# Node norm, edge counts and neighbour aggregation of a graph kernel merged into one first stage

### Which function is being tuned?

```python
n   = layernorm(x)
deg = count of edges per dst, plus 1 (self loop)
agg = sum over edges and self loops of n[src] * deg[src]**-0.5 * deg[dst]**-0.5   # graph branch
gnn = agg @ W                                                                    # 768 x 768
att = linear_attention(n, w_qkv)            # 12 heads, elu + 1 on queries and keys
x   = x + (gnn + b) + (att @ w_proj + b_proj)
```

### What was edited?

One stage, `counts_aggregate_stage`, runs first and replaces node norm, counts and aggregation. The node norm's statistics move from VectorE to ScalarE, and the node transposes go between passes 3, 4 and 5. The self loop is added by a matmul into the counts' banks; degree sum and far mask are made by ScalarE straight from PSUM (the mask has the other sign). Counts are placed as int16 at once. Nodes are scaled by the inverse root degree and split into two parts during passes 6 to 9. The aggregation goes by block of columns in three fp32r passes, its counts split in a ring of four. The logit weights are folded in the output projection, loaded by GpSimd. Linear attention reads the normalised nodes from another buffer.

```diff
+    SCALE_AT, TURN_AT, SPLIT_AT, RING = 1, 3, 6, 4
 # VectorE, per pass: rows_out(t) with its three operations goes
                 for g in range(PASSES):
                     with dve.Fori(0, groups) as i:
                         make(g, first, i)
                     if g >= 1:
-                        rows_out(g - 1)
+                        inverse(g - 1)
+                def counts_low(n):
+                    dve.wait_ge(c_high, n + 1)
+                    nc.vector.tensor_tensor(clo[:, n % RING, :], whole[:, n % TILES, cols(n // TILES)],
+                                            chi[:, n % RING, :].bitcast(F32), ALU.subtract).then_inc(c_split, 1)
 # TensorE, per pass
                     for c in range(CH):
+                        low, high = max(NT * g, CW * c), min(NT * (g + 1), CW * (c + 1))
+                        if low < high:
+                            nc.tensor.matmul(ps[0:NT, b + c, low - CW * c:high - CW * c], one[:], one[:, low - NT * g:high - NT * g], ...)
                         mm = nc.tensor.matmul(ps[0:NT, b + c, 0:CW], zero[:], idx[:, cols(c)], start=False, stop=True, ...)
                     mm.then_inc(fin, 1)
                     if g >= 1:
                         transposes(g - 1)
+                    if TURN_AT <= g < TURN_AT + FC // 2:
+                        turn_nodes(2 * (g - TURN_AT))
+                        turn_nodes(2 * (g - TURN_AT) + 1)
 # TensorE, aggregation
-                for f in range(FC):
-                    for t in range(TILES):
-                        for c in range(CH):
-                            mm = nc.tensor.matmul(ps[:, 3 * (f % 2) + c, 0:CW], k.x_node[:, t, P * f:P * f + P],
-                                                  k.counts[:, t, cols(c)], start=(t == 0), stop=(t == TILES - 1))
+                for c in range(CH):
+                    for t in range(TILES):
+                        n = c * TILES + t
+                        pe.wait_ge(c_split, n + 1)
+                        for f in range(FC):
+                            u = FC * c + f
+                            mm = three_passes(nc, ps[:, u % 8, 0:CW], (xhi[:, t, P * f:P * f + P], xlo[:, t, P * f:P * f + P]),
+                                              (chi[:, n % RING, :], clo[:, n % RING, :]), t == 0, t == TILES - 1)
 # ScalarE, per pass
                 for t in range(PASSES):
                     act.wait_ge(fin, t + 1)
+                    nc.scalar.activation(st[:, t % 2, :]..., banks, ACT.Copy, accum_out=dinv[:, t:t + 1]).then_inc(staged, 1)
+                    act.wait_ge(staged, t + 1)
+                    nc.scalar.activation(dinv[:, t:t + 1], dinv[:, t:t + 1], ACT.Sqrt).then_inc(deg_root, 1)
+                    nc.scalar.activation(far[:, t % 2, :]..., banks, ACT.Relu, scale=BIG, bias=big[:]).then_inc(far_made, 1)
                     if t >= 1:
                         place(t - 1)
+                    if TURN_AT <= t < TURN_AT + FC // 2:
+                        place_nodes(2 * (t - TURN_AT))
+                        place_nodes(2 * (t - TURN_AT) + 1)
+                    if SCALE_AT <= t < SCALE_AT + 2:
+                        nodes_normed(range(5 * (t - SCALE_AT), 5 * (t - SCALE_AT) + 5))
+                    if t >= SPLIT_AT:
+                        nodes_scaled(split_in[t - SPLIT_AT])
 # output projection, VectorE
         def chunk_out(dve, o, banks, done, out):
+            for u in range(3 * o, min(3 * o + 3, FOLDS)):
+                fold(dve, u)
             dve.wait_ge(done, o + 1)
 # order of the stages
-            norm_nodes_stage(k, a["x"])
+            counts_aggregate_stage(k, a["x"], a["src"], a["dst"], a["dst_groups"])
             linear_attention_stage(k, a["L0_kv"], a["L0_q"], rows)
-                counts_stage(k, a["src"], a["dst"], a["dst_groups"])
-                aggregate_stage(k, a["L1_W1"], a["L1_att1"], 4, 512, a["L1_W2"], a["L1_att2"])
-            mix_project_stage(k, a["L0_out"], a["L0_bias"], a["xT"])
+            mix_project_stage(k, a["L0_out"], a["L0_bias"], a["xT"], a["L1_W1"], a["L1_att1"], 4, 512, a["L1_W2"], a["L1_att2"])
```

More of the change, by code:

```diff
@@ L419, in counts_stage @@
     hot, free = [k.sem(f"onehot_made{g}") for g in range(PASSES)], [k.sem(f"onehot_free{g}") for g in range(PASSES)]
-    fin, staged, diag, summed = k.sem("counts_done"), k.sem("counts_staged"), k.sem("counts_diag"), k.sem("counts_summed")
+    fin, staged, far_made = k.sem("counts_done"), k.sem("counts_staged"), k.sem("far_made")
     turned, placed, far_out = k.sem("counts_turned"), k.sem("counts_placed"), [k.sem(f"far_stored{h}") for h in range(2)]
+    padded, kept, loops = k.sem("counts_padded"), k.sem("counts_kept"), k.sem("self_loops")
+    loaded = [k.sem(f"x_loaded{g}") for g in range(2)]
+    total, less, spread, var, rooted, scaled, normed = (k.sem(f"ln0_{n}") for n in (
+        "total", "less", "spread", "var", "root", "scaled", "normed"))
+    deg_root, deg_inv, x_high, x_low = (k.sem(f"deg_{n}") for n in ("root", "inverse", "x_high", "x_low"))
+    c_high, c_split, c_used, done, out = (k.sem(f"agg_{n}") for n in ("c_high", "c_split", "c_used", "done", "out"))
+    dg, rowd, rows_out, row_pad = (k.sem(f"agg_{n}") for n in ("diag", "row", "row_out", "row_pad"))
     with ExitStack() as ctx:
@@ L434, in counts_stage @@
         zero = k.sb("zero_weights", [NT, NT], F16, ctx=ctx)
-        hs = k.sb("hot_src", [NT, U, TP], F16, ctx=ctx)
+        one = k.sb("unit_weights", [NT, NT], F16, ctx=ctx)
+        shared = k.sb("hot_src", [P, U * TP], F16, ctx=ctx)
+        hs = shared[0:NT].rearrange("p (u n) -> p u n", u=U)
+        dg_sb = shared[0:NT, 0:2 * T].bitcast(F32).rearrange("p (t n) -> p t n", t=TILES)
+        dinvb = shared[:, 2 * TP:4 * TP].bitcast(F32)
         hd = k.sb("hot_dst", [NT, U, NT], F16, ctx=ctx)
@@ L458, in _ @@
                                allow_small_or_imprecise_dtypes=True).then_inc(row, 1)
+                nc.gpsimd.memset(big[:], -BIG).then_inc(loops, 1)
+                nc.gpsimd.tensor_copy(one[:], k.ident[0:NT, 0:NT]).then_inc(loops, 1)
+                pool.wait_ge(total, TILES)
+                nc.gpsimd.tensor_scalar(nmean[:], sums[:, 0, :], -1.0 / D, None, ALU.mult).then_inc(less, 1)
+                pool.wait_ge(spread, TILES)
+                nc.gpsimd.tensor_scalar(rstd[:], sums[:, 1, :], 1.0 / D, EPS, ALU.mult, ALU.add).then_inc(var, 1)
+                for t in range(TILES):
+                    pool.wait_ge(x_high, t + 1)
+                    nc.gpsimd.tensor_tensor(xlo[:, t, :], k.x_node[:, t, :], xhi[:, t, :].bitcast(F32), ALU.subtract).then_inc(x_low, 1)
             @block.vector
@@ L503, in make, with inverse @@
                                                 None, ALU.is_equal).then_inc(hot[g], 1)
[L505 to L514, removed]
+                def inverse(t):
+                    dve.wait_ge(deg_root, t + 1)
+                    nc.vector.reciprocal(dinv[:, t:t + 1], dinv[:, t:t + 1]).then_inc(deg_inv, 1)
                 for g in range(PASSES):
@@ new lines, in sums_out @@
+                def sums_out(u):
+                    f, c = u % FC, u // FC
+                    dve.wait_ge(done, u + 1)
+                    nc.vector.tensor_tensor(k.nT[:, f, cols(c)], ps[:, u % 8, 0:CW], dinvb[:, cols(c)], ALU.mult).then_inc(out, 1)
+                for n in range(RING):
+                    counts_low(n)
+                inverse(PASSES - 1)
+                nc.vector.memset(dinvb[:, T:TP], 0.0).then_inc(row_pad, 1)
+                dve.wait_ge(deg_inv, TILES)
+                for t in range(TILES):
+                    nc.vector.tensor_scalar(dg_sb[:, t, :], k.ident[0:NT, 0:NT], dinv[:, t:t + 1], None, ALU.mult).then_inc(dg, 1)
@@ L525, in _ @@
+                dve.wait_ge(row_pad, 1)
+                for n in range(RING, UNITS):
+                    counts_low(n)
+                    if n % TILES == 2 and n > TILES:
+                        if n < 2 * TILES:
+                            dve.wait_ge(rows_out, 3)
+                        for f in range(FC):
+                            sums_out(FC * (n // TILES - 1) + f)
+                for f in range(FC):
+                    sums_out(FC * (CH - 1) + f)
             @block.tensor
             def _(pe):
+                fills = 0
@@ L535, in transposes, with turn_nodes @@
                                                      st[:, t % 2, tile_cols(s)], k.ident[0:NT, 0:NT])
                         mm.then_inc(turned, 1)
+                        fills += 1
+                def turn_nodes(c):
+                    nonlocal fills
+                    pe.wait_ge(normed, TILES)
+                    for q in range(3):
+                        pe.wait_ge(placed, fills - 1)
+                        for t in range(4 * q, min(4 * q + 4, TILES)):
+                            mm = nc.tensor.transpose(ps[:, 6 + fills % 2, NT * (t % 4):NT * (t % 4) + NT],
+                                                     k.x_node[:, t, P * c:P * c + P], k.ident[0:NT, 0:NT])
```

(143 more changed lines are left out.)

211 lines of the change are left out of this document (77 added, 134 removed).

### What did one profiled run look like?

How to read it: one execution, slowest core, us unless ns; L and a number is a source line. 1 busy time by engine, 2 the same in 40 slices (tenths; PEclk the granted TensorE clock), 3 DMA queues, 4 the chain that set the end, 5 groups by cost and what they waited for, 6 DMA issues and landing times. The chain is left out here.

```text
span 3007.3 us, 33710 instructions
## 1 busy us (share of the span) xinstructions
PE 2587.1 (86%) x12123; PEld 2115.7 (70%) x12123; DVE 1629.0 (54%) x2516; ACT 943.3 (31%) x1337; POOL 386.4 (13%) x371
## 2 busy tenths in 40 slices
PE   4998787989949957999999997999699496998994
PEld 3996454569729945976667766999699253976883
DVE  4338886641438865113233955888411844426995
ACT  3100013020117723210122235777311312215881
POOL 0000000000030030000000005888100310030003
PEclk9999898999869978997989998999899698799996
DMA  4400002530059962100112545333421200136996
GB/s 140 169 16 11 4 21 90 163 121 11 1 146 423 422 219 80 32 22 13 40 51 82 173 131 149 103 104 106 145 69 39 72 0 22 43 103 278 418 418 212
DMA packets 122506, 365.52 MB, mean 122 GB/s; under 512 B 44008, under 2 KB 56193, under 8 KB 112093
## 3 DMA queue, kind: packets, MB, share of 16 engines
q1 hardware_dynamic: 86060, 277.93, 26.5%
q10 hardware_dynamic: 18400, 55.09, 5.1%
q0 software_dynamic: 17920, 30.81, 3.8%
HBM read 269.03 MB, written 94.67 MB: 121 GB/s over the span
## 5 line engine op out<-in xcount | busy, mean ns | idle before, releaser
L1250 PE MATMUL ps<-g_p_hi,g_h 125*128 125x418 f32 x960 | 269.8, 360 | 22.2 <-DMA g_h<-h_projected 18.3
L1250 PEld LDWEIGHTS ps<-g_p_hi,g_h 125*128 125x128 f32 x960 | 183.1, 191 | 27.8 <-DMA g_h<-h_projected 18.7
L1250 PE MATMUL ps<-g_p_lo,g_h 125*128 125x418 f32 x480 | 171.3, 357 | 0.0
L1250 PE MATMUL ps<-e_wh,e_xh 128*128 128x384 f32 (+1 forms) x456 | 167.6, 368 | 0.3 <-DVE e_wl L1408 0.3
L1250 PE MATMUL ps<-e_wl,e_xh 128*128 128x384 f32 (+1 forms) x456 | 162.9, 357 | 0.0
L1250 PE MATMUL ps<-e_wh,e_xl 128*128 128x384 f32 (+1 forms) x456 | 162.8, 357 | 0.0
L1612 DVE TENSOR_TENSOR e_wl<-e_w,e_wh 128x1536 fp32r<-128x1536 f32 x84 | 145.0, 1752 | 11.2 <-ACT e_wh L1561 10.8
L2638 PE MATMUL ps<-g_p,normed 125*128 125x418 f32 x360 | 129.5, 521 | 17.4 <-DVE g_p L2751 17.4
L1408 DVE TENSOR_TENSOR e_wl<-e_w,e_wh 128x2304 fp32r<-128x2304 f32 x48 | 122.7, 2558 | 35.6 <-ACT e_wh L1372 35.6
L1250 PE MATMUL ps<-w_hi,h_hi 128*125 128x384 f32 (+1 forms) x320 | 110.8, 346 | 27.1 <-DVE w_lo L2914 16.5
L558 PE MATMUL ps<-hot_src,hot_dst 125*125 125x418 f16 x588 | 125.8, 370 | 3.3 <-DVE hot_dst L502 3.2
(11 more groups left out here) (519 smaller groups left out, 6254.7 us busy)
## 6 DMA issues: line engine op xcount, KB each, us to landing
e_w<-in_L_experts SPq DMA_DIRECT2D x84, 768.0 KB, 10.4
e_w<-in_L_experts SPq DMA_DIRECT2D x48, 1152.0 KB, 9.9
e_x<-expert_rows SPq DMA_DIRECT2D x52, 384.0 KB, 11.2
expert_rows<-e_y ACTq DMA_DIRECT2D x52, 384.0 KB, 7.0
h_projected<-gp_h ACTq DMA_DIRECT2D x40, 448.0 KB
g_h<-h_projected SPq DMA_DIRECT2D x20, 896.0 KB
expert_rows<-la_zeros ACTq DMA_DIRECT2D x9, 1536.0 KB
wa_w<-in_L_W SPq DMA_DIRECT2D x16, 768.0 KB, 4.4
```

The lines of the kernel that those rows point to most:

```text
L1250: mm = nc.tensor.matmul(out, lhs[a], rhs[b], start=(start and m == 0), stop=(stop and m == 2))
```

### How fast was the old version?

| | before |
|---|---|
| time, median of 3 runs | 3014.18 us (3011.36 to 3017.76) |
| the profiled execution | 3009.16 us, span 3007.3 us |
| TensorE (PE) busy | 2587.1 us, 86% of the span |
| VectorE (DVE) busy | 1629.0 us, 54% |
| ScalarE (ACT) busy | 943.3 us, 31% |
| GpSimd (POOL) busy | 386.4 us, 13% |
| mean granted TensorE clock | 0.909 of full |

### What did the forecast say?

The stages were taken to stand in line, so time goes where a stage's own path shortens. 38 + 13 + 24 - 13 - 14 - 7 = 41 us less gave 2973 us, 8 times in 10 between 2952 and 2995.

### Did it help?

Change in run time: -1.0%.

The changed kernel takes 2982.79 us (median of 4 runs, 2977.52 to 2986.60) against 3013.20 us (now 4 runs too): a ratio of 0.9896, 95% interval 0.9881 to 0.9912, so 30 us less. The profiled execution took 2986.39 us, span 2984.6 us. TensorE is busy 2579.7 us (2587.1 before), ScalarE 1008.1 (943.3), GpSimd 419.6 (386.4), VectorE 1613.0 (1629.0): sums that say little of where the time went. The stretches say it. First windows of the kernel after, one stretch a line: busy us and instructions of TensorE, its weight loads, VectorE, ScalarE and GpSimd, then granted clock, DMA share, GB/s.

The account below looks back on a forecast made before the run.

Parts of the forecast that it names:

- this 38 us: Start of the kernel: with the counts first, the node norm hides behind the passes, so 38 us go.
- the old fronts: Ahead of the passes before the change: norm and counts' front together were taken to need 46 + 17 us.
- the new start: Start of the changed kernel: the passes were expected to begin at about 25 us.
- The aggregation: Aggregation stage: 540 matmuls of 418 columns at 0.19 us each, 103 us instead of 127, so 24 us go.
- The pause between passes and aggregation: Between passes and aggregation: the pause shrinks from about 17 us to about 4, so 13 us go.
- ScalarE at the ends of the passes: Pass boundaries: row copies, mask and root precede the tiles TensorE awaits; 1.5 us at nine boundaries, 13 us added.
- VectorE's freed time: Pass boundaries: it lies where VectorE waits for TensorE anyway; no saving of its own was given.
- The node transposes: In three passes: node transposes, paced by ScalarE's copies, add about 14 us.
- the allowance of 7 us: Passes and projection's start: GpSimd splitting beside the one-hots, and new loads meeting the projection's own, add 7 us.
- The folds: Output projection: folds (larger group 33.2 us) should stay hidden, with VectorE busy 6.57 of 50 us.

### Why the forecast held, and where its terms were off

The forecast was 2973 us, 41 less, in a range of 2952 to 2995; measured was 2982.8, 30 less. Below, a pass is the counting of one tile of destinations, and a gap the time from a pass's last one-hot to the next pass's first; the kernel has ten passes, of which the first two run into each other, and so eight gaps.

**The main cause of the gain** is that the node norm runs beside the edge-count passes and no longer ahead of everything. With norm and transposes put back ahead of the passes, in a kernel otherwise like the changed one, the time was 3019.3 us against 3013.7 before the change (ratio 1.0013): the whole gain was gone. Before, 44.1 us of norm and 11.8 us of the counts' own front (loads and ranges, from linear attention's last instruction to the first one-hot) were paid one after the other; now the first one-hot comes at 14.8 us, and 1.0 us lies between the aggregation and linear attention. That is 40 us less, and with linear attention and the projection's front, each over 1 us shorter, 42.8. The forecast gave this 38 us, but as 46 + 17 less 25: it took the old fronts for 7 us longer than they were and the new start for 10 us later than it came. That its difference was nearly right is luck.

**The aggregation** was forecast at 103 us instead of 127, from the rate of the projection's matmuls (0.19 us each). It took 108.3, so 18.9 were saved and not 24: TensorE comes out of the last passes at a granted clock of 0.80 in the window of 230 to 240 us (44 matmuls, then 57 in the next ten), and small matmuls for the degree rows stand inside (2.7 us). With fp32 matmuls instead, its group took 129.3 us and the kernel 3005.5 us. The pause between passes and aggregation was forecast to shrink by 13 us and shrank by 13.8; this is read from the two traces, and no run undid it alone.

**ScalarE at the ends of the passes** was forecast to add 13 us, because the mask and the root of the degrees stand ahead of the copy that TensorE waits for, and VectorE's freed time lies where it waits anyway. The mechanism was right, the size some 3 us high: the ordinary gaps grew from 4.9 to 6.0 us or a little more, all eight by about 10 us without the node transposes. With mask and root put behind the copies an ordinary gap fell from 6.0 to 4.6 us, the eight by 9.9 us in all, and the kernel took 2967.1 us. That three VectorE operations of 2.5 us together left the gap can then have given a few tenths of a microsecond (4.9 against 4.6); no run shows it alone.

**The node transposes** in three of the gaps were forecast at 14 us. Those gaps were 5 us longer than the others, 15 in all, and as short as the others with the transposes ahead of the passes.

**The term that was most off** is the allowance of 7 us for two things at once: GpSimd's splitting of the nodes beside the one-hots, and the meeting of loads at the projection's start. The splitting alone cost about 14 us in the last three passes. While GpSimd subtracts, 1.9 us for each tile, VectorE finishes one instruction in that time, a one-hot of 0.25 us taking 1.8; passes 7, 8 and 9 took 14.8, 13.7 and 9.1 us against 7.5 to 8.1 before. With the subtractions on VectorE, in the gaps, they took 7.7, 7.9 and 7.6 us and the kernel 2962.3 us, with ScalarE's work still beside them. The Trainium skill, page "SBUF — State Buffer", section "Who interferes with whom", says that VectorE's tensor_scalar can enter a mode that takes the pair of ports it shares with GpSimd, and that whoever issues second then blocks for the whole instruction of the other; the trace agrees, one blocked one-hot of 1.8 to 2.2 us for each subtraction of 1.9. That it is this pair of ports is the page's explanation; the runs show only that the slowdown comes and goes with GpSimd's instructions. The meeting of loads at the projection's start cost nothing: its matmuls began at 608.4 us with the new loads and at 608.0 us without.

**The folds** of the logit weights were forecast to stay hidden under the projection, because VectorE was busy only 6.57 of 50 us there. They cost 6.7 us. The share was no guide: VectorE's own order counts. The folds stand ahead of the evacuation of the banks and of the next weights' low part, and held these up by 13.7, 16.1 and then, with a wait of 7.2 us for a reload of the attention vectors, 22.7 us. A chunk (a sixth of the projection) takes 20.7 us, and with two buffers only a delay within that stayed hidden. TensorE waited 4.9 us at 693 us and came back at a lower granted clock (0.84 from 700 to 705 us). Without the folds the projection's matmuls spanned 124.7 us against 131.4 with them; the kernel's time was 2979.5 us, too little less to show it by itself.

In sum, forecast savings were 75 us and measured 75.5 (42.8, 13.8, 18.9): the fronts 5 us more than forecast, the aggregation 5 less, an agreement by luck. Forecast costs were 34 and measured 45.2: about 10 for 13 at the ends of the passes, 15 for 14 in the transposes, 21 for 7 in splitting and projection, less 1 that the earlier passes gave back. The miss of 11 us lies in the splitting and the folds.

### What carries over to other kernels?

Work that leans on other engines can be hidden beside a long stage, as the norm was here, but its price is paid at the places where another engine waits, and the mean busy share doesn't show it. Order within an engine's queue decides what a shared boundary costs: first what another engine waits for, then the rest. Before moving elementwise work to GpSimd to spare VectorE, look at what VectorE does in the same microseconds; here ten subtractions were cheaper in VectorE's own gaps.

### What did the runs show of the hardware?

- A GpSimd subtraction of 125x768 fp32 took 1.9 us, on VectorE 0.95 us. Four in a row beside VectorE's f16 one-hots left VectorE one instruction for each, whether that takes 0.54 or 0.25 us alone.
- TensorE's granted clock stayed down while it waited for one-hots. It was 1.00 from 163 to 169 us, in a gap in which TensorE was busy 3.29 of 6 us, then 0.50, the lower of its two levels (1.2 of 2.4 GHz), from 170.4 to 178.3 us, where TensorE waited up to 2.5 us between groups of matmuls. With the subtractions off GpSimd the same pass had 0.58 in its first 3.8 us and 1.00 in the next four.
- Three fp32r passes of 418 columns took about 0.60 us (108.3 us for 180 products, the degree rows and a slow first stretch in it), one fp32 product 0.71 us (127.2 for 180).
